# Another order for VectorE's steps in a fused channel-attention block: where the group sums, squares, centring, finish and last softmax stand

### What does this kernel compute?

```python
def _layernorm_c(x, w, b):            # over the 192 channels of a pixel, eps 1e-5
    mu = jnp.mean(x, axis=1, keepdims=True)
    var = jnp.mean(jnp.square(x - mu), axis=1, keepdims=True)
    return (x - mu) / jnp.sqrt(var + EPS_LN) * w[None, :, None, None] + b[None, :, None, None]

x_norm = _layernorm_c(gn(x), ln1_w, ln1_b)          # gn: 32 groups; x is (4, 192, 64, 64) float32
q = _dwconv3x3(_conv1x1(x_norm, wq), dwq)           # the same for k and v
q = q / norm(q, axis=-1); k = k / norm(k, axis=-1)  # 8 heads of 24 channels, 4096 pixels
attn = softmax(einsum('bndl,bnel->bnde', q, k) * scale[None], axis=-1)
out = einsum('bnde,bnel->bndl', attn, v)
x = x + _layernorm_c(out.reshape(B, C, H, W), ln2_w, ln2_b)
```

### Which lines change?

- The 13 gsum sums that GpSimd did go to VectorE: in odd steps ahead of the fourth pair of taps, in even ones behind the last tap. The sums of the output's squares stay on GpSimd.
- The sum of squares for z moves from the start of a step to the end of the one before; in even steps it stands between the two halves of the finish.
- In odd steps the finish of chunk d-4 and the centring of chunk d+3 move from the end of the step to the fourth and fifth pair of taps. In even steps without a softmax the multiplication by rstd moves from behind the second pair of taps to ahead of the fifth (n = 4), in odd steps to behind the first pair.
- In softmax steps "var" goes ahead of "rk" on TensorE, and the multiplication by rstd stands behind the softmax.
- In the last step stages 0 to 4 of the last softmax stand between taps. Step 13 has a list of its own on TensorE.

```diff
-SOFT = "n d0 rk var d1 at T0 d2 o0 T1 o1 c0 T2 o2 c1 c2 mo gram c3"
+SOFT = "n d0 var rk d1 at T0 d2 o0 T1 o1 c0 T2 o2 c1 c2 mo gram c3"
...
+    CH - 3: "d0 vo d1 T0 d2 T1 c0 c3 c1 T2 c4 c2 gram",
...
-            def sum_g(c):                     # GpSimd
-                pool.wait_ge(g_done, c + 1)
...
-                nc.gpsimd.tensor_tensor(gsum, z[:, c % 3, 0], z[:, c % 3, 1], ALU.add).then_inc(gsum_half, 1)
-                pool.wait_ge(gsum_half, c + 1)
-                nc.gpsimd.tensor_tensor(gsum, gsum, z[:, c % 3, 2], ALU.add).then_inc(gsum_done, 1)
...
             for d in range(CH):               # VectorE
+                ahead, out, odd = in_range(d + 3), 0 <= d - 4 < CH - 6, d % 2 == 1
                 if soft:
-                    softmax(b, 0)
-                    if ln:
-                        sum_squares(d + 2)
-                    for stage in range(1, 3):
+                    for stage in range(3):
                         softmax(b, stage)
                     tap_pair(d, 0)
-                    for stage in range(3, 6):
+                    for stage in range(3, 8):
                         softmax(b, stage)
                     if ln:
                         normalise(d + 2)
-                    for stage in range(6, 8):
-                        softmax(b, stage)
...
                 else:
-                    if ln:
-                        sum_squares(d + 2)
...
                     tap_pair(d, 0)
+                    if ln and odd:
+                        normalise(d + 2)
...
-                if not soft:
-                    tap_pair(d, 1)
-                    if ln:
+                for n in range(1, ROUNDS + 1):
+                    if gn and n in (1, 2):
+                        group_norm((d + 3) // 4, n + 3)
+                    if ln and not soft and not odd and n == 4:
                         normalise(d + 2)
-                for n in range(1, ROUNDS + 1):
-                    if gn and n in (2, 4):
-                        group_norm((d + 3) // 4, 3 + n // 2)
+                    if odd and n == 4:
+                        if ahead:
+                            sum_g(d + 3)
+                        if out:
+                            finish(d - 4)
+                    if odd and n == 5 and ahead:
+                        center(d + 3)
+                    if d == CH - 1 and n in (4, 5, 6):
+                        softmax(B - 1, n - 4)
                     if d == CH - 1 and n == ROUNDS:
-                        softmax(B - 1, 0)
-                    if n > 1 or soft:
-                        tap_pair(d, n)
-                if d % 2 == 0 and in_range(d + 3):
+                        for stage in (3, 4):
+                            softmax(B - 1, stage)
+                    tap_pair(d, n)
+                if not odd and ahead:
+                    sum_g(d + 3)
                     center(d + 3)
-                if 0 <= d - 4 < CH - 6:
-                    finish(d - 4)
-                if d % 2 == 1 and in_range(d + 3):
-                    center(d + 3)
-            for stage in range(1, 6):
-                softmax(B - 1, stage)
+                if not odd and out:
+                    scale_output(d - 4)
+                if ahead:
+                    sum_squares(d + 3)
+                if not odd and out:
+                    add_residual(d - 4)
+            softmax(B - 1, 5)
```

More of the change, by code:

```diff
@@ L105 @@
                                        if t[0] in ("var", "mean", "ovar", "gm", "gv", "vo", "mo")]
+CONVS = [(c, n) for what, n, c in RING if what == "c"]
 def behind(tok):
@@ L113, in conv_n, with all_conv @@
 def conv_n(c, t):
-    return 4 * c + c // 2 + t + 1
+    return CONVS.index((c, t)) + 1
+def all_conv(c):
+    return max(conv_n(c, t) for t in range(NT))
 def out_n(q, g):
@@ L355, in load_z @@
                 if c >= 4:
-                    sp.wait_ge(conv_done, conv_n(c - 2 if c % 2 else c - 3, SPLIT))
+                    sp.wait_ge(conv_done, all_conv(c - 2 if c % 2 else c - 3))
                 load_x(z[:, c % 3], c, z_in[c % 3])
@@ L367, in load_residual @@
                 elif q == LATE_OUT:
-                    sp.wait_ge(conv_done, conv_n(CH - 1, SPLIT))
+                    sp.wait_ge(conv_done, all_conv(CH - 1))
                 elif q < CH - 1 and q > LATE_OUT:
@@ L496, in sum_out @@
                 nc.gpsimd.tensor_tensor(first, first, square_of(q, 2), ALU.add).then_inc(osum_done, 1)
-            def sum_g(c):
-                pool.wait_ge(g_done, c + 1)
-                pool.wait_ge(mean_done, c)
-                if c % 2 == 0 and c >= 8:
-                    pool.wait_ge(fin_done, c - 7)
-                nc.gpsimd.tensor_tensor(gsum, z[:, c % 3, 0], z[:, c % 3, 1], ALU.add).then_inc(gsum_half, 1)
-                pool.wait_ge(gsum_half, c + 1)
-                nc.gpsimd.tensor_tensor(gsum, gsum, z[:, c % 3, 2], ALU.add).then_inc(gsum_done, 1)
             group_rstd(0)
@@ L510, in _ @@
                     group_rstd((d + 3) // 4)
[L511 to L516, removed]
+                if d % 2 == 0 and in_range(d - 4) and d < CH - 2:
                     sum_out(d - 4)
@@ L552, in affine @@
                         act.wait_ge(x3_in[g], 32)
-                    act.wait_ge(conv_done, conv_n(1, SPLIT))
+                    act.wait_ge(conv_done, all_conv(1))
                 else:
@@ L913, in split_tap @@
                     if m == CH // 2 - 1:
-                        dve.wait_ge(conv_done, conv_n(CH - 1, SPLIT))
+                        dve.wait_ge(conv_done, all_conv(CH - 1))
                     elif m > 1:
@@ L1119, in _ @@
             finish(CH - 6)
+            finish(CH - 5)
             add_squares(LATE_OUT, 1)
-            scale_output(CH - 5)
-            add_squares(LATE_OUT, 2)
-            add_residual(CH - 5)
             finish(CH - 4)
@@ L1219, in sum_in_two_parts @@
                 pe.wait_ge(osum_half, c // 2 + 1)
-                pe.wait_ge(o_done, out_n(CH - 6, 2))
+                q = c - c % 2
+                pe.wait_ge(o_done, out_n(q, 2))
                 cols = slice(HN * (c % 2), HN * (c % 2) + HN)
-                nc.tensor.matmul(stat[:, :], mean_bd[:, :], square_of(CH - 6, 0)[:, cols], start=True, stop=False)
-                nc.tensor.matmul(stat[:, :], mean_bd[:, :], square_of(CH - 6, 2)[:, cols], start=False, stop=True).then_inc(ovar_done, 1)
+                nc.tensor.matmul(stat[:, :], mean_bd[:, :], square_of(q, 0)[:, cols], start=True, stop=False)
+                nc.tensor.matmul(stat[:, :], mean_bd[:, :], square_of(q, 2)[:, cols], start=False, stop=True).then_inc(ovar_done, 1)
             def conv(tok):
@@ L1377, in _ @@
                     elif what == "ovar":
-                        if c in (CH - 6, CH - 5):
+                        if c < CH - 2:
                             sum_in_two_parts(tok)
                             continue
-                        pe.wait_ge(osum_done, c // 2 + (c < CH - 6) + (c == CH - 1))
+                        pe.wait_ge(osum_done, c - CH // 2)
                         channel_sum(tok, square_of(c - c % 2, 0)[:, HN * (c % 2):HN * (c % 2) + HN], ovar_done)
```

### What does the profiler show before the change?

How to read it: one execution, slowest core, us unless ns; L and a number is a source line. 1 busy time by engine, 2 the same in 40 slices (tenths; PEclk the granted TensorE clock), 3 DMA queues, 4 the chain that set the end, 5 groups by cost and what they waited for, 6 DMA issues and landing times.

```text
span 621.7 us, 14173 instructions
## 1 busy us (share of the span) xinstructions
PE 542.4 (87%) x5664; PEld 279.1 (45%) x5664; DVE 487.7 (78%) x543; ACT 436.0 (70%) x956; POOL 99.5 (16%) x94
## 2 busy tenths in 40 slices
PE   2889898899989989998888989998888989896882
PEld 1643455455544445354444355354454455562220
DVE  2694398888978879779978879679968489796586
ACT  1436595787775977888945988888945988882571
POOL 3000020201200503040510503040500500000000
PEclk9669899999998989999989989999979999997995
DMA  9538499679947689679939385568719465874266
GB/s 200 87 68 208 106 205 202 136 166 212 201 112 166 131 220 186 149 193 230 224 59 252 85 203 161 140 190 202 191 37 250 91 166 165 225 189 103 51 145 159
DMA packets 86440, 100.53 MB, mean 162 GB/s; under 512 B 13604, under 2 KB 63336, under 8 KB 86376
## 3 DMA queue, kind: packets, MB, share of 16 engines
q1 hardware_dynamic: 85680, 99.19, 68.9%
q10 hardware_dynamic: 696, 0.45, 0.4%
HBM read 35.11 MB, written 12.58 MB: 77 GB/s over the span
## 4 chain that ended last, share of the span: by engine, by line
PE 38%; DVE 33%; ACT 12%; issue 5%; POOL 4%; DMA 3%; SPq 2%; ACTq 0%; DVEq 0%
PE slot L1241 11%; DVE vt L895 11%; DVE vs L895 6%; PE slot L1305 5%; PE stat L1195 3%; PE gs L1285 3%; PE slot L1257 3%; POOL gsum L503 3%; PE slot L1309 3%; PE slot L1235 3%; PE slot L1273 2%; ACT Yq L639 2%; DVE z L887 2%; DVE xr L950 2%; DVE z L882 2%
## 5 line engine op out<-in xcount | busy, mean ns | idle before, releaser
L1241 PE MATMUL slot<-z,wT 64*128 64x512 f32 x768 | 181.2, 611 | 6.6 <-ACT Yq L639 3.3
L895 DVE SCALAR_TENSOR_TENSOR vt<-Yv,dw_v,vt 128x1024 f32<-128x1024 f32 x120 | 172.1, 1434 | 1.9
L1241 PEld LDWEIGHTS slot<-z,wT 64*128 64x128 f32 x768 | 72.0, 190 | 91.8 <-issue 85.9
L1257 PE MATMUL slot<-P,wdw 64*32 64x256 f32 x3072 | 98.0, 390 | 0.5 <-DMA P<-Yq 0.2
L895 DVE SCALAR_TENSOR_TENSOR vs<-Yv,dw_v,vs 128x1024 f32<-128x1024 f32 x56 | 78.7, 1406 | 5.9 <-ACT Yv L668 5.9
L503 POOL TENSOR_TENSOR gsum<-z 128x512 f32<-128x512 f32 x13 | 35.9, 2761 | 274.9 <-ACT z L558 274.9
L1257 PEld LDWEIGHTS slot<-P,wdw 64*32 64x32 f32 x3072 | 57.5, 108 | 40.1 <-issue 23.9
L679 ACT ACTIVATE acc<-acc 128x256 f32<-128x256 f32 x168 | 67.9, 424 | 0.0
L639 ACT ACTIVATE Yq<-slot,bias 128x512 f32<-128x512 f32 x96 | 60.6, 690 | 0.0
L724 ACT ACTIVATE acc<-slot 128x1024 f32<-128x1024 f32 x48 | 48.9, 1019 | 16.6 <-PE slot L1257 16.3
L1273 PE MATMUL slot<-ident,acc 128*128 128x128 f32 x384 | 52.4, 279 | 2.5 <-ACT acc L724 2.4
(11 more groups left out here) (194 smaller groups left out, 655.6 us busy)
## 6 DMA issues: line engine op xcount, KB each, us to landing
P<-Yq SPq DMA_DIRECT2D x384, 132.0 KB, 3.8
z<-in_x_dram SPq DMA_DIRECT2D x30, 384.0 KB, 5.8
xr<-in_x_dram SPq DMA_DIRECT2D x26, 384.0 KB, 7.0
xs<-in_x_dram SPq DMA_DIRECT2D x24, 384.0 KB, 5.7
out_dram<-xr SPq DMA_DIRECT2D x24, 384.0 KB, 5.8
qkT<-in_x_dram SPq DMA_DIRECT2D x4, 384.0 KB, 6.5
out_dram<-qkT SPq DMA_DIRECT2D x4, 384.0 KB, 4.2
xr<-in_x_dram SPq DMA_DIRECT2D x6, 128.0 KB, 10.9
```

The lines of the kernel that those rows point to most:

```text
L895: nc.vector.scalar_tensor_tensor(out=o, in0=src, scalar=wcol, in1=o, op0=ALU.mult, op1=ALU.add).then_inc(done if n == ROUNDS else step, 1)
L1241: last = nc.tensor.matmul(dst[:, HN * j:HN * j + HN], wT[half(j), g, 128 * t:128 * t + 128], zb[half(j), g, :], start=(g == 0), stop=(g == ...
L1257: last = nc.tensor.matmul(dst[32 * k:32 * k + 32, at:at + PX], wdw[half(h), NG * t + g, dd, :], P3[half(h), t, g, :].rearrange("p (a e) -> ...
```

### How long did it take before?

| what | before |
|---|---|
| median of 3 runs | 624.59 us (622.67 to 625.16) |
| the profiled execution, time and span | 623.5 us, 621.7 us |
| TensorE busy (matmul) | 542.4 us, 87% |
| VectorE busy | 487.7 us, 78% |
| ScalarE busy | 436.0 us, 70% |
| GpSimd busy | 99.5 us, 16% |
| gsum additions on GpSimd (L503 alone, 13 times) | 35.9 us, mean 2761 ns |
| gsum additions on VectorE (L865 and L867, 3 times each) | means 689 and 691 ns |
| taps on the full tile, L895 vt, 120 times | 172.1 us, mean 1434 ns |
| VectorE idle ahead of the multiplication by rstd (L887) | 20.9 us in all |

### What did the forecast say?

The prediction saw no single limit and expected the gain from waits: 8 us (steps 6 and 10) + 5.5 (last softmax) + 1.5 (other steps) = 15, less 2 for new waits, giving 611.6 us, range 602 to 621.

### Faster or slower?

New time over old: 1.0172, so slower.

| kernel | median | against the kernel before, 95% interval |
|---|---|---|
| before | 624.29 us (622.67 to 625.16) | |
| with the change | 635.07 us (632.5 to 636.59) | 1.0172 [1.0132, 1.0211] |

The change makes the kernel 1.7% slower, by 10.8 us.

What follows compares the result with a forecast made beforehand.

Steps and rivals of the forecast that it cites:

- The last softmax between taps gives 5.5 us: Last step: with five of the softmax's eight stages between taps, about 5.5 us of its 12.9 us go.
- Steps 6 and 10 give 4 us each: Three more pairs of taps fill VectorE's 6.18 us wait ahead of the rstd multiplication; 4 us each, nothing more in step 7.
- The other steps give 1.5 us: The first four steps, the earlier squares and the softmax steps together gain some 1.5 us.
- The strongest way to the other side: Even steps: TensorE's mean waits for VectorE's last tap, stalling Gram product and c3 2 to 4 us in seven steps; about 630.
- VectorE's work falls by some 4 us: Whole kernel: 13 sums add 18 us to VectorE, less slowing of taps saves 26 us or less; not the gain's source.

### Why was the prediction wrong?

The prediction was 611.6 us in a range of 602 to 621, with 0.83 on faster; measured were 635.1 us.

**The main cause was not in the sum at all.** The change gives TensorE, and with it ScalarE, a list of its own for step 13, in which the convolution c3 comes ahead of c1 and c2 of q and k, c4 ahead of c2, and the Gram product last. The prediction had no term for it: it put it at nothing, without a reason. With that one line taken out the changed kernel took 621.6 us, 0.9963 of the kernel before; with it, 1.0172. It costs 13 us, more than the whole loss of 10.8. The evacuation of c3 overwrites the buffer that VectorE's taps of step 13 read, so ScalarE stood for 8.94 us until VectorE's last tap of that step, and everything queued behind it on ScalarE, in the PSUM slots and on TensorE (7.92 us idle) stood with it. Moving VectorE's last tap of step 13 4.1 us earlier made ScalarE's wait and TensorE's 4.0 us shorter each. The code said so: the evacuation waits for `vt_done`, and the place of c3 behind the Gram product in the other lists kept that wait short (1.30 us before, and that for TensorE). A second part is that c2 now comes last, so that the copies for the next step were late and TensorE stood 4.17 us for them; what this costs by itself was not tried.

**The cost came from three parts together.** Put alone into the kernel before, the list cost 2.4 us, as VectorE still had taps to make while the squares for the last softmax were late. In the changed kernel it cost 8 us with the last softmax at its old place, and 13 us with it between taps. Two parts of the change made it dearer. The change also moves the finish of an output chunk (3.8 us) between the taps, so the last tap of step 13 comes that much later; with that finish put back behind the taps the kernel took 1.0083 of the kernel before instead of 1.0172, 5.6 us less (4.0 us by the traces). And the first softmax stage, among the taps of step 15, stood for 10.89 us waiting for late squares, with seven taps undone.

**"The last softmax between taps gives 5.5 us": right in sign only where its inputs are in time.** Without the list, putting the softmax back behind the taps raised the time from 0.9963 to 1.0003, so the move is worth 2.5 us, less than half of my term. The softmax began 5.9 us earlier than in the kernel before (560.48 against 566.33 us), but took 15.2 us instead of 12.9, since taps now stand between its stages. With the list the move seems to cost about 3 us: putting the softmax back changed 1.0172 to 1.013, with intervals that overlap, and made the trace 3.2 us shorter.

**"Steps 6 and 10 give 4 us each": right in size by luck, wrong in place.** From the start of step 6 to that of step 8 the kernel before took 70.4 us, the changed one 67.3. Steps 10 and 11 together went from 71.4 to 66.8 us. That is 7.7 us. But the even ones, where I had filled a wait of 6.18 us with taps, gave nothing (36.3 against 36.7 us for step 6, 36.2 both for step 10): GpSimd had used that pause for its sums of squares, and now they slowed two instructions of VectorE by 4.2 us together. I had also miscounted: two more pairs of taps stand ahead of the multiplication by rstd, not three, and these two, worth 4.3 us undisturbed, took 8.5 us. The gain is in steps 7 and 11 (3.5 and 4.5 us), for which I had counted nothing beyond the 8; in step 7 GpSimd's addition of 9.55 us and TensorE's wait of 4.88 us for it are gone.

**"The other steps give 1.5 us": wrong; they took 7.4 us.** These are the first four steps and those with and behind a softmax. Up to step 13 the seven even steps together became 11.7 us longer (step 0 by 4.6, step 2 by 1.7, the softmax steps 4, 8 and 12 by 5.0) and the six odd ones 12.0 us shorter, which leaves nothing: with the list and the earlier softmax both taken out, the kernel took 624.1 us, 1.0003 of before. The strongest way to the other side that I named was that in even steps TensorE waits at the mean for VectorE's sum; it is real, with 10.8 us of waits in all, and costs less than the 2 to 4 us in each of seven steps that I gave it. (That sum was wrong in itself: seven times 2 to 4 us, less 5.5 us for the softmax, ends at 633 to 647 us and not at 630. The measured 635 us lies near it, but came about in another way.) Moving only these sums back to GpSimd (in the kernel without the list) took nearly all the waits away and gave 3.5 us: steps 0 and 1 became 6.0 us shorter and three later steps 3.3 us longer. The softmax steps did not gain by it. What lengthened them is another thing; the timeline of step 8 before, from the first tap through the softmax to the second:

```profile
327.92 0.73 DVE L892 TENSOR_SCALAR vt<-Yv,dw_v 128x1024 f32<-128x1024 f32 x1
328.90 0.15 DVE L1006 TENSOR_TENSOR qs<-gs,scl 96x2 f32<-96x2 f32 x1 [0.25 <-PE gs L1339]
...
338.60 11.08 DVE L895 SCALAR_TENSOR_TENSOR vt<-Yv,dw_v,vt 128x1024 f32<-128x1024 f32 x7
```

and after:

```profile
329.73 0.74 DVE L886 TENSOR_SCALAR vt<-Yv,dw_v 128x1024 f32<-128x1024 f32 x1
...
333.05 0.15 DVE L1000 TENSOR_TENSOR qs<-gs,scl 96x2 f32<-96x2 f32 x1 [2.58 <-PE gs L1337]
...
343.75 9.14 DVE L889 SCALAR_TENSOR_TENSOR vt<-Yv,dw_v,vt 128x1024 f32<-128x1024 f32 x7
```

From tap to tap it took 10.7 us and now takes 14.0, of which 2.58 us are a wait for TensorE (0.25 before), which now has the variance ahead of the softmax's factors. That this order is the reason was not tried by itself.

**"VectorE's work falls by some 4 us": wrong by about 6 us.** The taps did give back 21.6 us (172.1 to 153.4 and 78.7 to 75.8). But the 13 sums cost 24 us and not 18, and the means of the two additions into gsum rose from 0.69 to 0.96 and 0.82 us. Only three of the 26 additions that moved are slow, one in each softmax step (2.84, 2.84 and 2.73 us, begun at 219.80, 359.30 and 493.84 us), and each lies on one of GpSimd's additions of squares (begun at 218.90, 358.41 and 492.22 us, each over 3 us long); the others take 0.68 or 0.69 us. In all VectorE's busy time rose by 1.6 us. The prediction itself did not rest on this term.

### What carries over to other kernels?

When an engine's list is reordered, follow each moved item through the engine that evacuates it, and look for the buffer it writes and who still reads it: an early item whose wait is long holds everything that is queued behind it in order. A stage placed between other work must have its inputs there; if they come late by something else, all the work behind it is late as well, whereas at the end it would have been done during the wait. And a pause of one engine may be the time in which its neighbour works undisturbed, so that filling it gives back less than the pause.

### What did the runs show of the hardware?

VectorE and GpSimd slow each other in both directions, by whole instructions. With GpSimd adding from 267.66 to 270.87 us, a tap begun at 268.58 us took 3.38 us instead of 1.28, and ended 1.1 us behind GpSimd's addition, which itself took 3.21 us, where it had taken 2.37 with VectorE idle. In the kernel before, one addition of 128x512 on GpSimd, begun at 302.12 us, took 9.55 us, when VectorE's taps followed each other without a gap, and others 1.28 us; the taps up to 309.26 us kept their 1.28 us, and the three begun from there on, over the end of this addition and the next one of GpSimd, took 5.69 us instead of 3.91. The Trainium skill, in "SBUF — State Buffer", section "Who interferes with whom", says that a VectorE instruction with two SBUF inputs contends with a GpSimd one that reads SBUF, and that the one that issues second fully blocks until the first has finished. The tap of 3.38 us agrees with it. The addition of 9.55 us does not: it was held far longer than until the end of the tap of 1.28 us that ran when it began, and here the measurement decides.

A tensor_scalar with one tensor input (the first tap of the split tile, begun at 273.08 us) was slowed as well, from 0.74 to 2.87 us, while GpSimd added from 272.14 to 275.40 us.
